# Numbering a graph layer's edges inside their block: per-bin scans ahead of time, or one-hot bins and triangular products group by group

**Profiler page.** One profiled execution on the slowest core, in us unless ns is written; L12 is line 12 of the kernel. 1 busy time (PEld: TensorE's weight loads), 2 busy tenths in 40 slices (PEclk: granted clock), 3 DMA queues, 4 the chain that ended last, 5 costly groups with the idle time before them and its releaser, 6 DMA issues. The chain is left out here.

```text
span 4902.0 us, 99734 instructions
## 1 busy us (share of the span) xinstructions
PE 2541.9 (52%) x20884; PEld 2413.5 (49%) x20884; DVE 3052.0 (62%) x11650; ACT 2060.2 (42%) x6402; POOL 3233.1 (66%) x3179
## 2 busy tenths in 40 slices
PE   2556656565655555533223333544436664765655
PEld 2446656555655545533113333544436664665655
DVE  4786665656677777865777663655536664443436
ACT  1209888888956556656342121222212222221201
POOL 0357777777777777773137777777777777777722
PEclk8777777777777777855556656777767887887977
DMA  5354444444434444321136556877755554765644
GB/s 153 107 142 105 120 121 123 123 121 122 113 111 122 122 119 126 105 57 23 38 111 201 179 180 193 270 235 252 240 174 175 172 175 128 205 200 151 190 140 129
DMA packets 460212, 719.83 MB, mean 147 GB/s; under 512 B 77847, under 2 KB 223763, under 8 KB 459758
## 3 DMA queue, kind: packets, MB, share of 16 engines
q1 hardware_dynamic: 284364, 357.15, 26.5%
q0 software_dynamic: 100480, 208.40, 14.9%
q10 hardware_dynamic: 74962, 149.74, 8.8%
HBM read 438.41 MB, written 278.98 MB: 146 GB/s over the span
## 5 line engine op out<-in xcount | busy, mean ns | idle before, releaser
L1867 POOL DMA_INDIRECT slots<-val,idx x1568 | 1626.0, 1037 | 516.8 <-issue 467.6
L832 POOL DMA_INDIRECT gath<-h_table,stage x1568 | 1514.4, 966 | 563.5 <-issue 457.0
L1817 ACT ACTIVATE val<-ps_val,w_lo 128x128 f32<-128x128 f32 x1568 | 432.3, 378 | 1672.0 <-PE ps_val L1748 1598.5
L1236 PE MATMUL ps_w<-spread,gath 128*128 128x128 f32 x3136 | 631.8, 384 | 500.6 <-ACT spread L1158 436.4
L1236 PEld LDWEIGHTS ps_w<-spread,gath 128*128 128x128 f32 x3136 | 589.0, 289 | 524.3 <-issue 523.2
L1222 PE MATMUL ps_pick<-tab,onehot 128*128 128x98 bf16 x9408 | 592.1, 232 | 274.2 <-DVE picked L877 245.8
L1222 PEld LDWEIGHTS ps_pick<-tab,onehot 128*128 128x128 bf16 x9408 | 557.9, 113 | 305.2 <-issue 297.4
L1748 PE MATMUL ps_val<-win,pick 128*128 128x128 f32 x3136 | 509.9, 331 | 323.7 <-DVE pick L1633 318.5
L1748 PEld LDWEIGHTS ps_val<-win,pick 128*128 128x128 f32 x3136 | 491.5, 247 | 336.4 <-issue 336.3
L1158 ACT ACTIVATE spread<-spread,alpha,neg_alpha 128x128 f32<-128x128 f32 x1568 | 624.3, 480 | 25.3
L1758 PE MATMUL ps_red<-back,hi_src 128*128 128x130 f32 x1836 | 333.9, 351 | 455.3 <-DVE hi_src L1648 364.7
(11 more groups left out here) (283 smaller groups left out, 2825.4 us busy)
## 6 DMA issues: line engine op xcount, KB each, us to landing
lo_rows<-lo_src_flat SPq DMA_DIRECT2D x196, 256.0 KB
lo_rows<-lo_dst_flat SPq DMA_DIRECT2D x196, 256.0 KB
drow<-dst_flat SPq DMA_DIRECT2D x196, 256.0 KB, 4.7
slots<-zero_rows ACTq DMA_DIRECT2D x40, 1048.0 KB
back<-slots SPq DMA_DIRECT2D x99, 393.0 KB
slots<-zero_rows ACTq DMA_DIRECT2D x45, 786.0 KB
back<-slots SPq DMA_DIRECT2D x98, 327.5 KB
slots<-zero_rows ACTq DMA_DIRECT2D x13, 2096.0 KB
```

The source lines that it names most:

```text
L832: pool.indirect_dma_start(gath[:, s, j, :], None, h_table, bass.IndirectOffsetOnAxis(ap=stage[s][:, j:j + 1], axis=0)).then_inc(s_gath[s], 16)
L1236: mm = pe.matmul(ps_w[q][:, 0:W], gath[:, s % RING, j, :], spread[:, q * GT + j, :], start=(j == 0), stop=(j == GT - 1))
L1817: cp = act.activation(val[:, slot, 0:D], ps_val[q][h][:, j, :], ACT.Copy, scale=w_lo[:, bass.ds((first + i * QV) * GT + h * HG + j, 1), 0])
L1867: pool.indirect_dma_start(slots[p], bass.IndirectOffsetOnAxis(ap=idx[q][:, tile:tile + 1], axis=0), val[:, q * GT + tile, :], None).then_i ...
```

**Starting point.**

- median of 3 runs: 4905.48 us (4899.39 to 4918.38)
- profiled execution, span: 4904.44 us, 4902.0 us
- GpSimd (POOL) busy: 3233.1 us, 66%
- VectorE (DVE) busy: 3052.0 us, 62%
- TensorE (PE) busy: 2541.9 us, 52%
- ScalarE (ACT) busy: 2060.2 us, 42%
- mean granted TensorE clock: 0.732 of full speed

**Computes.**

```python
h = jnp.maximum(_layernorm(x), 0.0)
x = x + _L0_gnn_ref(h, edge_index, W, a_src, a_dst, bias)   # softmax-weighted sum into dst, elu
h = jnp.maximum(_layernorm(x), 0.0)
# second layer
alpha = jnp.concatenate([h[src], h[dst]], axis=-1) @ weight
alpha = edge_weight * alpha
sums = segment_sum(alpha, src, num_segments=12500)
counts = segment_sum(ones, src, num_segments=12500)
x = x + sums / jnp.maximum(counts, 1.0)[:, None] + bias
```

**Patch.** Nothing is counted or ranked ahead. In the first layer only the earlier edges of the same bin in the same partition of the same group are counted (`count_alike`, in the last chunk). In the second layer each group makes its one-hot bins (128 x 8 x 98), TensorE multiplies them by a strict triangle and by ones and adds the running totals of the region, and VectorE picks each edge's rank out of that product with a multiplication and a reduction, then works out the slot in a chain of small operations. Reading back now starts with a region's own loop and leaves out its last four groups, so 7, 9, 17 and 25 blocks fall to an iteration of four groups where it was 7, 9, 14 and 20.

```diff
-SEGMENTS = ((0, 0, 9, 0, 0, 0, ((1, 11),)), (0, 0, 1, 0, 0, 9, ()),
-            (1, 0, 14, 7, 0, 0, ((2, 7),)), (1, 0, 1, 0, 0, 14, ()),
-            (2, 1, 11, 9, 0, 0, ((3, 9),)), (2, 1, 1, 0, 0, 11, ()),
-            (3, 2, 7, 14, 0, 0, ()), (4, 3, 5, 20, 0, 0, ()))
+SEGMENTS = ((0, 0, 0), (1, 0, 7), (2, 1, 9), (3, 2, 17), (4, 3, 25))
...
-        def rank_bin(dve, r, n, semaphore, at):
...
-        def settle(dve, r, at):
...
-                def place_bins():
...
-                def sum_spans(c, s):
...
+                def count_alike(s):
+
+                    if s == 0:
+                        first(dve.memset(place_f[:], 0.0))
+                    elif s < GT:
+                        first(dve.tensor_tensor(alike[:, :, 0:GT - s], bins_g[:, :, s:GT], bins_g[:, :, 0:GT - s],
+                                                ALU.is_equal))
+                        first(dve.tensor_tensor(earlier[:, :, s:GT], earlier[:, :, s:GT], alike[:, :, 0:GT - s],
+                                                ALU.add))
...
+                chunk(add=NCH - 2, norm=NCH - 1)
+                chunk(add=NCH - 1, between=count_alike)
...
-                    dve.scalar_tensor_tensor(slot_f[v][:], key[:, cols], turn_col[:], place_f[:, cols], ALU.is_equal,
-                                             ALU.mult).then_inc(s_slot, 1)
...
+                def mark(turn, first, i):
+                    hold(dve, s_hot[1], turn * NSG + i * QV + (first + 1))
+                    dve.tensor_tensor(hot[:, first % 2, :, :], iota_b.unsqueeze(1).broadcast_to([P, GT, NB]),
+                                      bins[:, columns(first, i)].unsqueeze(2).broadcast_to([P, GT, NB]),
+                                      ALU.is_equal).then_inc(s_hot[0], 1)
+
+                def rank_group(turn, first, i):
...
+                    hold(dve, s_hot[1], g + 3)
+                    dve.tensor_tensor(ranked[:], hot[:, first % 2, :, :],
+                                      ps_rank[:, 0:NB].unsqueeze(1).broadcast_to([P, GT, NB]),
+                                      ALU.mult).then_inc(s_slot, 1)
+                    dve.tensor_tensor(so_far[:, :], so_far[:, :], ps_rank[0:1, P:P + NB], ALU.add
+                                      ).then_inc(s_hot[2], 1)
+                    hold(dve, s_slot, n + 1)
+                    dve.tensor_reduce(rank, ranked[:], X, ALU.add).then_inc(s_slot, 1)
+                    hold(dve, s_slot, n + 2)
+                    dve.scalar_tensor_tensor(rank, rank, done_f[:, r:r + 1], place_f[:, cols], ALU.subtract,
+                                             ALU.add).then_inc(s_slot, 1)
+                    hold(dve, s_slot, n + 3)
+                    hold(dve, s_idx, turn * NSG + i * QV + (first + 1))
+                    dve.tensor_scalar(fits, rank, 0.0, None, ALU.is_ge).then_inc(s_slot, 1)
+                    dve.tensor_tensor(here_f, rank, first_slot[:, cols], ALU.add).then_inc(s_slot, 1)
+                    hold(dve, s_slot, n + 4)
+                    dve.scalar_tensor_tensor(fits, rank, cap, fits, ALU.is_lt, ALU.mult).then_inc(s_slot, 1)
+                    hold(dve, s_slot, n + 6)
+                    dve.scalar_tensor_tensor(fits, key[:, cols], pass_col, fits, ALU.is_equal,
+                                             ALU.mult).then_inc(s_slot, 1)
                     hold(dve, s_scat[v], i * (16 * GT) + (first // QV * (16 * GT) + 16))
...
+                    dve.tensor_tensor(here_f, here_f, fits, ALU.mult).then_inc(s_slot, 1)
+                    hold(dve, s_slot, n + 8)
+                    dve.tensor_tensor(idx[v][:], here_f, trash_g[:], ALU.add).then_inc(s_idx, 1)
...
+                    for p, r, per in SEGMENTS:
+                        group_masks(turn, SA[p], 0)
+                        mark(turn, SA[p], 0)
+                        rank_group(turn, SA[p], 0)
...
+                                if ahead:
+                                    group_masks(turn, SA[p] + q + 1, i)
+                                    mark(turn, SA[p] + q + 1, i)
+                                for n in () if last else parts(per, QV)[q]:
+                                    own_masks(turn, p, i, n)
                                     if n > 1:
+                                        add_block(turn, p, i, n - 2)
...
+                                if ahead:
+                                    rank_group(turn, SA[p] + q + 1, i)
+                            for n in () if last else range(max(per - 2, 0), per):
+                                add_block(turn, p, i, n)
...
+                        step(SCAT[p] // QV - 1, True)
+                        region_ends(turn, p)
...
+                def count_group(turn, first, i):
...
+                    pe.matmul(ps_rank[:, 0:NB], con[0:1, C_ONES:C_ONES + P], so_far[:, :], start=True, stop=False)
+                    for j in range(GT):
+                        pe.matmul(ps_rank[:, 0:NB], below_b, hot[:, first % 2, j, :], start=False, stop=(j == GT - 1))
+                    for j in range(GT):
+                        mm = pe.matmul(ps_rank[0:1, P:P + NB], ones_b[:, 0:1], hot[:, first % 2, j, :], start=(j == 0),
+                                       stop=(j == GT - 1))
+                    mm.then_inc(s_hot[1], 1)
```

More of the change, by code:

```diff
@@ L74 @@
 MAGIC = 1.5 * 2.0 ** 23
[L75 to L81, removed]
+CHAIN = 8
+RANK_STEPS = NSG * CHAIN + 2 * NR + 3
 def parts(n, of):
@@ L130, in build @@
     g_table = dram("g_table", (NP + 4 * P, D), F32)
-    slots = [dram(f"slots{r}", (TRASH + (T - PADT + 2) * P, RW), F32) for r in range(NR)]
+    slots = [dram(f"slots{r}", (TRASH + GT * P, RW), F32) for r in range(NR)]
     whole = ExitStack()
@@ L850, in _ @@
                 dve.memset(bins[:, PADT + 1:T], 200.0)
-                dve.tensor_scalar(minus_bin[:], iota, -1.0, 1.0, ALU.mult, ALU.add)
+                dve.memset(rounds[:], 1)
+                first(dve.tensor_scalar(trash_g[:], iota[:, 0:GT], float(P), float(TRASH), ALU.mult, ALU.add))
+                dve.tensor_scalar(trash_g[:], trash_g[:], con[:, C_PART:C_PART + 1], None, ALU.add)
                 dve.tensor_scalar(pass_at[:], iota[:, 0:NB + 2], float(W), None, ALU.mult).then_inc(s_wins, 1)
@@ L1099, in _ @@
                 chunk(norm=0, look=1)
-                with dve.Fori(0, COUNT_CHUNKS) as c:
+                with dve.Fori(0, NCH - 2) as c:
                     chunk(add=c, norm=c + 1, look=c + 2)
[L1102 to L1124, removed]
+                bins_g = bins[:, :].rearrange("p (g j) -> p g j", j=GT)
@@ new lines, in _ @@
+                earlier = place_f[:, :].rearrange("p (g j) -> p g j", j=GT)
+                def count_alike(s):
[6 more added lines that the diff above has]
+                                                ALU.add))
+                    elif s == GT:
+                        first(dve.tensor_scalar(hi_dst[:], neg_dl[:], -1.0 / W, 0.5 / W - 0.5, ALU.mult, ALU.add))
+                    elif s < GT + 3:
+                        first(dve.tensor_scalar(hi_dst[:], hi_dst[:], MAGIC if s == GT + 1 else -MAGIC, None, ALU.add))
@@ L1126, in _ @@
+                chunk(add=NCH - 2, norm=NCH - 1)
+                chunk(add=NCH - 1, between=count_alike)
+                first(dve.memset(hi_dst[E % P:P, PADT:PADT + 1], -1.0))
+                dve.memset(hi_dst[:, PADT + 1:T], -1.0)
             @block.scalar
@@ L1368, in _ @@
                 link(pool.tensor_copy(w_lo[:, :, 0], w_c[:]))
+                first_slot = neg_dl[:, :].rearrange("p (g j) -> p g j", j=GT)
+                for r in range(NR):
+                    pool.tensor_scalar(neg_dl[:, SA[r] * GT:SA[r + 1] * GT], bins[:, SA[r] * GT:SA[r + 1] * GT],
+                                       float(CAPS[r] * P), 0.0, ALU.mult, ALU.add).then_inc(s_slots, 1)
+                pool.wait_ge(s_slots, NR)
+                pool.tensor_tensor(first_slot, first_slot, trash_g[:, :].unsqueeze(1).broadcast_to([P, NG, GT]),
+                                   ALU.subtract)
                 pool.wait_ge(s_w1, 16)
@@ L1429, in build @@
         sums = sb(agg_stack, "sums", [P, BATCHES * BATCH, RS])
-        w_top = sb(st, "w_top", [P, D])
+        spare = scores[:, :, :].rearrange("p a b -> p (a b)")
+        w_top = spare[:, 0:D]
+        below_b = wext[:, 0:P // 2].bitcast(BF16)
+        ones_b = wext[:, P // 2:P // 2 + 1].bitcast(BF16)
+        iota_b = wext[:, P // 2 + 1:P // 2 + 1 + NB // 2].bitcast(BF16)
+        rank, fits, here_f = (spare[:, D + k * GT:D + (k + 1) * GT] for k in range(3))
+        done_f = spare[:, D + 3 * GT:D + 3 * GT + NR]
+        pass_col = spare[:, D + 4 * GT:D + 4 * GT + 1]
+        filled = spare[0:1, D + 5 * GT:D + 5 * GT + NR]
+        hot = sb(st, "bin_hot", [P, 2, GT, NB], BF16)
+        ranked = sb(st, "ranked", [P, GT, NB])
+        so_far = sb(st, "so_far", [1, NB])
         h2_blk = sb(st, "h2_blk", [P, 2, D])
@@ L1441, in build @@
         val = sb(st, "val", [P, QV * GT, RW])
```

(115 more changed lines are left out.)

199 lines of the change are left out of this document (60 added, 139 removed).

**Predicted.** GpSimd's pace, about 10.7 us a group, was taken to bound both edge stages unless another engine's step exceeded it. 85 us credited against 250 over the pace and about 25 for region starts: net +190, 5095 us, range 4950 to 5240.

**Effect.** The edit hardly moved the run time (+0.35%).

The changed kernel took 4926.15 us (median of 15, 4910.94 to 4940.03), the one before 4906.77 us (15 runs): a ratio of 1.0035, interval 1.0028 to 1.0043. The profiled execution took 4930.43 us, its span 4928.4 us.

A forecast was written before the change was run, and what follows sets the result against it.

The forecast's parts named there:

- within half a per cent: Whole kernel: the outcome that its time changes by no more than half a per cent, chance 0.06.
- The steps of regions 2 and 3: Second layer: group steps of 11.2 and 12.2 us over 56 and 44 groups, 28 + 66 us over the pace.
- the starts of regions: Second layer: four region starts, where the chain can't run ahead, add about 25 us.
- The pace of GpSimd: Both edge stages run at GpSimd's pace; second layer: scatter 1,037 ns plus 0.30 us gap, about 10.7 us a group.
- The gain in the first layer: First layer: GpSimd recovers part of 106.5 us of waits and the tail loses ranks and settling; 85 us credited.
- The wide operations: Second layer, VectorE: masks of 784 elements, their product with the rank table and the reduction cost 0.96 us each.
- The counter-case: VectorE's wide operations at half cost, blocks hiding waits: GpSimd keeps its pace, 4840 us; chance of faster 0.15.
- The step without blocks: Second layer: a group's step without blocks takes 9 to 10 us, just inside GpSimd's pace.
- the chain: Second layer, every group: three wide operations, eight small ones at 0.23 us and dependent waits of 0.25 us, about 6.4 us.
- the pick mask: Second layer, each group's step: a mask costing 0.78 us beside the chain.
- Regions 4 and 5: Second layer: steps of 14.2 and 15.2 us over 24 and 16 groups, 84 + 72 us over the pace; index behind blocks.
- The crowding of blocks: Four later regions: 1.75, 2.25, 4.25, 6.25 blocks a group, each adding 0.6 to 0.96 us mask and 0.285 us sum.

**Why the prediction was wrong by 169 us.**

Regions are counted from 1 here: the scatters run through five, of 40, 60, 48, 28 and 20 groups.

**The main cause of the measured outcome.** The kernel lost 0.35% because two large effects nearly cancel: 164 us won ahead of the second layer's first scatter (2565.4 to 2401.2 us) and 189 us lost during its scatters (2135.5 to 2324.2 us), nearly all in regions 4 and 5, 534 to 721 us. That they come so close to each other is chance; the prediction gave "within half a per cent" 0.06.

The gain is the catching up of the first edge stage, once ScalarE's counting and VectorE's per-bin ranking are both gone: with both put back into the changed kernel, their output unused, the first scatter came at 2566.1 us. The loss has two parts that were measured. With the blocks read back spread over all groups of regions 4 and 5, as before the change, these regions took 668 us, 53 less. With the ranking's wide work cut down besides (VectorE's three operations over 2 bins in place of 98, TensorE's counts for one tile in place of eight) they took 555 us, against 679 in a control at full size; in both of these an edge's slot was its own position. So the larger part is the length of the ranking in a loop that VectorE and TensorE pass in turn for each group. 21 us stay open.

**The miss in the prediction's own terms.** It forecast 85 us won and 275 lost; in the two profiles 164 were won and 189 lost. So the gain was put 79 us too small and the loss 86 too large. The steps of regions 2 and 3 were forecast to lose 94 us and lost 24; another 25 were added for the starts of regions, whose cost lies within the measured times of the regions; region 1, given no term, gained 21. Against that, regions 4 and 5 lost 30 us more than forecast.

**The pace of GpSimd: right.** One scatter took 1,037 ns before and 1,042 after, and the groups of region 2, where the ranking fits, took 10.75 us each against the 10.7 forecast.

**The gain in the first layer: right in sign, half in size, and its mechanism incomplete.** The prediction credited 85 us, from GpSimd's waits of 106.5 us and a shorter tail. It was 164: 42 up to the last gather and 122 behind it. The step that failed is the tail, taken for the cost of the ranks and settling in it. These were 19 us of it, behind the last addition. The rest was a lag: GpSimd starts 14 groups ahead, and before the change the sums stayed 136 us and more behind for the whole stage, 118.7 us from last gather to last sum, because counting on ScalarE held the first half at GpSimd's pace and ranking on VectorE the second. With both gone the lag fell to 27 us by the fifth of 14 chunks, and the last sum came 10.7 us behind the last gather. Put back alone, counting made the first scatter 5.6 us later, ranking 60.6, both 164.9.

**The wide operations: right.** They were taken as 0.96 us for 784 elements and measured 969 ns (marks), 969 ns (product) and 970 ns (reduction). The counter-case, half that cost, did not come. The Trainium skill ("VectorE: DVE Perf Modes", What auto-detection actually checks) gives a two-source operation its double rate only when every tensor is 16-bit with step ±1; the marks are 16-bit, but one of their inputs (`bins`) repeats each element 98 times, a step of 0, and the trace agrees in that they cost as much as the product, which writes f32. The Trainium skill (same page, The TRN2 errata) gives (N + 151) / 0.96 ns for an fp32 `tensor_tensor` addition; taken over to the product, that is an estimate of 974 ns, against 969 measured.

**The step without blocks: too dear, and added up too high.** Its terms were 6.4 us for the chain, 0.78 for the pick mask and 1 to 2 for semaphores and TensorE's counts. That is 8.2 to 9.2 us, and the prediction went on with 9 to 10. The eight small operations, priced at 0.23 us each, measured 168 to 237 ns. The waits between them came to about 0.7 us a group in region 2, where the sum has about 1.7. The wait for TensorE's counts was 2.6 us a group in region 1, which has no blocks, but 0.8 in region 2 and 0.4 in region 3, where VectorE works on blocks meanwhile. So regions 2 and 3 lost 2 and 22 us where 28 and 66 were forecast. Region 1 gained 21, which was not forecast: its scatters took 1,006 ns each in place of 1,071. Why was not pursued.

**Regions 4 and 5: the sum about right, the reason wrong.** The prediction gave them 84 + 72 us; they lost 77 + 109. Groups with blocks in region 5 took (327.1 - 4 x 10.7) / 16 = 17.8 us, not 15.2. The step was priced by VectorE's work alone: TensorE's block sums had no term. The reason given was that the index comes behind the blocks and their waits for rows read back. The trace has 57 us of VectorE's waits for those rows in regions 4 and 5 (45.6 and 11.3), but 102.6 us for TensorE's sums, and 192.1 us of TensorE's for VectorE's marks. With the index moved ahead of the blocks GpSimd waited 3 us for indices and 336 us for values, and the kernel was 118 us slower. What bounds the step is the loop: marks, counts, block sums, additions, ranks. Which link GpSimd sees last depends on the order. TensorE's clock may add to it: the granted clock in region 5, as a mean over the region, was 0.87 of full speed (2.4 GHz) before and 0.77 after, and the 600 products of the block sums took 0.30 us each before and 0.34 after, some 22 us in all. What of that is a cause of the waits and what a result of them was not separated.

**The crowding of blocks: priced by the block only.** 17 and 25 blocks in fewer iterations were counted as more work a group. Spread over all iterations, as before the change, they gave back 55 us (4871.22 us). The groups without blocks at the end of region 5 took 10.2 to 10.7 us each, GpSimd's pace, so leaving four groups empty throws their slack away.

**The starts of regions: too dear.** 25 us were added for four of them. From a region's first scatter to that of its second group it took 16.2, 18.1, 19.4 and 19.2 us before in regions 2 to 5, and 16.8, 19.1, 21.2 and 23.5 after: 8 us more in all.

**What to carry to other kernels.**

Before pricing what a removal frees, ask how far behind its producer a consumer starts, and whether it ever gets time to catch up: the tail of a stage can be that first lag carried to the end, and removing one of two loads that keep it may bring much less than its share (with both put back the first scatter came 165 us later, with each alone 6 and 61). Price work that is added to two engines which wait for each other by the length of their common loop against the pacing engine's step, not by either engine's busy share (VectorE was busy 418 of 720 us in the two regions that lost), and spread work evenly where a fixed pace stands above the loop.

**What was not expected of the hardware.**

The running total enters the counts as an f32 product of one row, and its two instructions took 0.71 us in the step shown, nearly as long as the eight bf16 products of 128 rows behind it (0.83 us). Nothing here was changed to test it.
